# One of a step's five tiles summed by TensorE in a PSUM bank of its own, in the rows stages of a two-layer graph network

### What does this kernel compute?

```python
def _layernorm(x, axis=-1, eps=1e-05):
    m = jnp.mean(x, axis=axis, keepdims=True)
    v = jnp.var(x, axis=axis, keepdims=True)
    return (x - m) / jnp.sqrt(v + eps)

# layer 0: h = (1 + eps) x + segment_sum(x[src], dst); h = relu(batch_norm(h @ W1 + b1)); h = relu(batch_norm(h @ W2 + b2)); returns x + h
# layer 1: h = where(indeg > 0, segment_sum(x[src], dst), x) @ W.T + b; h = batch_norm(relu(h))
x = _layernorm(x + layer0(x), axis=-1)     # = layernorm(2 x + relu(batch_norm(...)))
x = _layernorm(x + layer1(x), axis=-1)
```

### What does the change do?

Tile 2 of each step (`HELD`) is no longer transposed and then added by VectorE. TensorE multiplies the input rows by the identity (in layer 0 by a doubled identity, made once by GpSimd) and accumulates onto that the four blocks of features, as plain float32 matmuls with the identity as the moving operand, in one of two PSUM banks that are set apart. bn_stats reads that bank, and ScalarE scales from it into SBUF, first of its three tiles. The other four tiles turn through six banks in place of eight.

```diff
+    HELD = N_ACT - 1
-    BANKS = 8
+    BANKS = 6
...
+        if layer == 0:
+            doubled = sb("doubled", [P, P])
+            doubled_done = sem("doubled_done")
...
+        def tile_sums(i, u):
+            return i * (U - 1) + u - (u > HELD)
+
+        def held(i):
+            return m.bank(BANKS + i % 2)[0:z.NT, :]
...
-                        nc.scalar.activation(rows[i % RING][:, u, :], rows[i % RING][:, u, :], ACT.Identity,
+                        nc.scalar.activation(rows[i % RING][:, u, :], held(i) if u == HELD else rows[i % RING][:, u, :],
+                                             ACT.Identity,
                                              scale=inverse[i % 2][:, u:u + 1], bias=offset[i % 2][:, u:u + 1]
                                              ).then_inc(norm_act, 1)
...
-                    norms(i, range(N_ACT) if i < LAST else range(U - 2, U - 1))
+                    norms(i, [HELD, *range(HELD)] if i < LAST else range(U - 2, U - 1))
...
+                if layer == 0:
+                    nc.gpsimd.tensor_scalar(doubled[:], m.ident[:], times, None, ALU.mult).then_inc(doubled_done, 1)
...
                     for u in range(U):
                         pe.wait_ge(normed_done, i + 1)
-                        n = i * U + u
-                        if n >= BANKS:
-                            pe.wait_ge(y_done, n - BANKS + 1)
-                        for k in range(z.KD):
-                            last = nc.tensor.transpose(m.bank(n % BANKS)[0:z.NT, k * P:(k + 1) * P],
-                                                       normed[i % 2][:, k, :].rearrange("p (n u) -> p u n", u=U)[:, u, :],
-                                                       m.ident[:])
+                        if u == HELD:
+                            if i >= 2:
+                                pe.wait_ge(norm_act, N_ACT * (i - 2) + 1)
+                            pe.wait_ge(own_in[i], PARTS)
+                            weight = doubled if layer == 0 else m.ident
+                            nc.tensor.matmul(held(i), weight[0:z.NT, 0:z.NT], rows[i % RING][:, u, :], start=True,
+                                             stop=False, skip_group_check=True)
+                            for k in range(z.KD):
+                                last = nc.tensor.matmul(held(i)[:, k * P:(k + 1) * P], columns(k, u), m.ident[:], start=False,
+                                                        stop=k == z.KD - 1, skip_group_check=True)
+                        else:
+                            n = tile_sums(i, u)
+                            if n >= BANKS:
+                                pe.wait_ge(y_done, n - BANKS + 1)
+                            for k in range(z.KD):
+                                last = nc.tensor.transpose(m.bank(n % BANKS)[0:z.NT, k * P:(k + 1) * P], columns(k, u),
+                                                           m.ident[:])
                         last.then_inc(turned, 1)
...
                 def moments(i, u):
-                    dve.wait_ge(y_done, i * U + u + 1)
-                    nc.vector.bn_stats(six[i % 2][:, u, :], rows[i % RING][:, u, :]).then_inc(six_done, 1)
+                    if u == HELD:
+                        dve.wait_ge(turned, i * U + u + 1)
+                    else:
+                        dve.wait_ge(y_done, tile_sums(i, u) + 1)
+                    nc.vector.bn_stats(six[i % 2][:, u, :], held(i) if u == HELD else rows[i % RING][:, u, :]
+                                       ).then_inc(six_done, 1)
...
                     for u in range(U + 2):
-                        if u < U:
+                        if u < U and u != HELD:
                             sums(i, u)
```

More of the change, by code:

```diff
@@ L1328, in _, with columns @@
             def _(pe):
+                if layer == 0:
+                    pe.wait_ge(doubled_done, 1)
                 for i in range(STEPS):
+                    def columns(k, u):
+                        return normed[i % 2][:, k, :].rearrange("p (n u) -> p u n", u=U)[:, u, :]
                     for u in range(U):
                         pe.wait_ge(normed_done, i + 1)
-                        n = i * U + u
-                        if n >= BANKS:
-                            pe.wait_ge(y_done, n - BANKS + 1)
-                        for k in range(z.KD):
-                            last = nc.tensor.transpose(m.bank(n % BANKS)[0:z.NT, k * P:(k + 1) * P],
-                                                       normed[i % 2][:, k, :].rearrange("p (n u) -> p u n", u=U)[:, u, :],
-                                                       m.ident[:])
+                        if u == HELD:
[15 more added lines that the diff above has]
+                                                           m.ident[:])
                         last.then_inc(turned, 1)
@@ L1361, in sums @@
                 def sums(i, u):
-                    n = i * U + u
-                    dve.wait_ge(turned, n + 1)
+                    n = tile_sums(i, u)
+                    dve.wait_ge(turned, i * U + u + 1)
                     nc.vector.scalar_tensor_tensor(rows[i % RING][:, u, :], rows[i % RING][:, u, :], times,
@@ L1393, in _ @@
                 for u in range(U - 2):
-                    last = nc.vector.tensor_scalar(rows[LAST % RING][:, u, :], rows[LAST % RING][:, u, :],
+                    from_ = held(LAST) if u == HELD else rows[LAST % RING][:, u, :]
+                    last = nc.vector.tensor_scalar(rows[LAST % RING][:, u, :], from_,
                                                    inverse[LAST % 2][:, u:u + 1], offset[LAST % 2][:, u:u + 1],
```

### What does the profiler show before the change?

One profiled execution on the slowest core, in us unless ns is written; L12 is line 12 of the kernel. 1 busy time (PEld: TensorE's weight loads), 2 busy tenths in 40 slices (PEclk: granted clock), 3 DMA queues, 4 the chain that ended last, 5 costly groups with the idle time before them and its releaser, 6 DMA issues. The chain is left out here.

```text
span 3108.5 us, 42613 instructions
## 1 busy us (share of the span) xinstructions
PE 2462.9 (79%) x9657; PEld 1591.7 (51%) x9658; DVE 1361.4 (44%) x2153; ACT 948.9 (31%) x1664; POOL 1548.7 (50%) x1729
## 2 busy tenths in 40 slices
PE   4787788777878778798998477786887788888865
PEld 2554455555555445567887444443444444444445
DVE  4444444343434434353333744443444454444538
ACT  2443444333443334345554611001111010110116
POOL 6555555555555555520000455566566666666633
PEclk9989898888888888889999588998998998988986
DMA  7665666565655656524323865566566666666668
GB/s 231 188 187 173 183 180 199 170 188 176 189 174 167 187 171 182 175 94 126 93 92 85 282 180 163 172 183 189 166 178 184 187 180 189 179 178 179 184 167 264
DMA packets 180571, 545.11 MB, mean 175 GB/s; under 512 B 48787, under 2 KB 51178, under 8 KB 175794
## 3 DMA queue, kind: packets, MB, share of 16 engines
q0 software_dynamic: 125120, 410.09, 44.4%
q1 hardware_dynamic: 33880, 78.23, 8.5%
q10 hardware_dynamic: 21544, 56.48, 5.5%
HBM read 493.06 MB, written 51.62 MB: 175 GB/s over the span
## 5 line engine op out<-in xcount | busy, mean ns | idle before, releaser
L796 PE MATMUL psum<-ring,select 128*125 x2600 | 1310.7, 627 | 46.0 <-issue 40.9
L563 POOL DMA_INDIRECT ring<-x_in,staged x782 | 743.5, 951 | 600.0 <-PE psum L796 308.5
L563 POOL DMA_INDIRECT ring<-x_d,staged x782 | 750.1, 959 | 478.7 <-issue 219.5
L796 PEld LDWEIGHTS psum<-ring,select 128*125 128x125 f32 x2600 | 497.8, 198 | 440.1 <-issue 387.9
L781 PE MATMUL psum<-rows_hi,select_r 128*125 128x512 f32 x500 | 371.6, 743 | 200.7 <-DVE rows_lo L662 145.0
L829 PE MATMUL psum<-sumsT_hi,w_hi 128*128 128x250 f32 x1248 | 417.8, 335 | 127.3 <-DVE sumsT_lo L685 63.6
L662 DVE TENSOR_TENSOR rows_lo<-ring,psum 128x512 fp32r<-128x512 f32 x400 | 269.5, 684 | 524.6 <-ACT psum L896 458.9
L894 ACT ACTIVATE rows_hi<-ring 128x512 fp32r x500 | 307.6, 624 | 348.3 <-issue 242.7
L829 PE MATMUL psum<-sumsT_hi,w_lo 128*128 128x250 f32 x1248 | 369.1, 296 | 4.8 <-issue 4.8
L829 PE MATMUL psum<-sumsT_lo,w_hi 128*128 128x250 f32 x1248 | 371.1, 297 | 1.1 <-issue 1.1
L829 PEld LDWEIGHTS psum<-sumsT_hi,w_hi 128*128 128x128 f32 x1248 | 261.4, 209 | 185.1 <-DVE sumsT_lo L685 71.9
(11 more groups left out here) (178 smaller groups left out, 2407.5 us busy)
## 6 DMA issues: line engine op xcount, KB each, us to landing
hidden_d<-of_layer ACTq DMA_DIRECT2D x25, 1000.0 KB
act_f<-hidden_d SPq DMA_DIRECT2D x24, 1000.0 KB
ring<-x_in,staged POOLq DMA_INDIRECT x782
ring<-x_d,staged POOLq DMA_INDIRECT x782
own<-x_in ACTq DMA_DIRECT2D x50, 224.0 KB
own<-x_d ACTq DMA_DIRECT2D x50, 224.0 KB
rows_r<-x_in SPq DMA_DIRECT2D x6, 1120.0 KB
x_d<-rows_r SPq DMA_DIRECT2D x6, 1120.0 KB
```

What stands on the lines that cost most here:

```text
L563: nc.gpsimd.indirect_dma_start(slot(s), None, table, bass.IndirectOffsetOnAxis(ap=staged[:, s:s + 1], axis=0)).then_inc(gathered[s], 16)
L796: whole = nc.tensor.matmul(agg(h), select[h][:, WHOLE_AT.index(p), :], of_chunk(pe, first, place), start=False, stop=n + 1 == WINDOW, skip ...
```

### What were the times without the change?

| what | us |
|---|---|
| time before, median of 3 runs | 3113.9 |
| lowest and highest of them | 3104.89, 3120.74 |
| time of the profiled execution | 3110.19 |
| its span in the profile | 3108.5 |
| rows stage of layer 0, from the first transpose to the last store issued | 1698.8 to about 1767 |
| rows stage of layer 1, from its batch norm constants to the end | 3025.4 to 3108.5 |
| VectorE, sum of one tile (125x512) | 0.68 |
| VectorE, bn_stats of one tile | 0.68 |
| ScalarE, scaling of one tile, from SBUF | 0.80 |

### Did it help?

New time over old: 1.0056, so slower.

The changed kernel takes 3127.89 us (median of 16 runs, 3121.51 to 3142.16), the kernel before 3112.88 us beside it (16 runs, 3094.85 to 3120.74). The ratio is 1.0056, with a 95% interval of 1.0039 to 1.0073: slower by 15 us in the medians, by some 17 by the ratio. The profiled execution took 3130.53 us.

A forecast was written before the change was run, and what follows sets the result against it. The prediction took the rows stages' two-step loop, nearly filled by VectorE, to wait for TensorE's held tile: 5.3 plus 10.4 is 15.7 us, 1.25 more per step, about 24 us over 19 or 20 steps; 3138 us, between 3118 and 3158.

The forecast's parts named there:

- this chain waits at tile 3: Rows stage loop: TensorE's start to the moments' end takes 10.4 us in place of 7.9, the held tile 3.8 of it.
- the one sum that the forecast reckoned as the saving: VectorE in the rows stages: 0.6 us less per step, some 6 us over both stages if TensorE delivered as before.
- That a plain float32 matmul is two instructions and a transpose one: TensorE, held tile: plain matmuls need two instructions of 512 columns and eight of 128, read from the gather's 2600 for 1300.
- The size of the held tile: TensorE, held tile: 3.0 to 5.0 us, likeliest 3.8, against 0.94 for a transposed tile.
- The sum: Rows stage loop: 5.3 us up to TensorE plus 10.4 behind gives 15.7 for two steps, about 24 us over 19 or 20 steps.
- the term per step: Rows stage loop: each step takes 7.9 us, 1.25 more than now.
- TensorE's work in a step: TensorE in the rows stage: its step grows from 4.7 to some 7.6 us, above the present 6.6.
- That the bank apart and the six banks cost nothing: PSUM in the rows stage: the held bank and six banks in place of eight cost nothing beside the longer chain.
- The strongest way to the other side: TensorE at full clock hides weight loads, held tile under 2 us, kernel 3108 us; faster was given 0.04.

### Why was the prediction right, and where it missed?

It forecast 3138 us, slower, within 3118 to 3158. Measured were 3127.89 against 3112.88 us, slower by 0.56% with an interval (0.39 to 0.73%) that lies wholly above 0.

- **The main cause.** A rows stage runs as a loop of two steps. ScalarE makes a step's features only when the moments of the step two before it are done, TensorE turns them, and VectorE sums and takes the moments on which the next features wait. The forecast was that this chain waits at tile 3 for TensorE's work on the held tile, and so it was. The changed kernel puts 3.4 us of TensorE (1.67 for the input rows, 1.71 for the features) ahead of tile 3, where a transposed tile takes 0.9, and the last 3.4 us of VectorE's work in the step begin with tile 3. From TensorE's start to the end of the step's moments it was 7.9 us and became 9.6, so the loop grew from 13.2 to 14.9 us, though VectorE had a sum less in every step.
- **What showed it.** With the held tile turned by transposes alone (its sum then lacks the input rows) the loop took 12.6 us, 0.6 less than before, which is the one sum that the forecast reckoned as the saving, and the kernel 3114.19. Without the pass of the input rows alone it took 13.43 us and the kernel 3116.62. With the same work as in the changed kernel, but behind the four other tiles, it took 12.8 us and the kernel 3115.74. In the changed kernel it was 14.9 us and 3127.89, in the one before 13.2 and about 3112.9. With the held tile behind the others the granted clock was 1.00, too, in place of 0.89; by an estimate from the row pass at either clock (1.67 and 0.93 us) that is 0.7 of the 2.1 us between 14.9 and 12.8, and the order the other 1.3.
- **That a plain float32 matmul is two instructions and a transpose one.** Read before from the gather, 2600 instructions for 1300 matmuls of the program, and so it is: 160 instructions at the plain matmuls of the features for 80 of the program. The Trainium skill, in "FP8 and Floating Point Precision" under "TensorE Precision Notes", says that true FP32 takes four passes through the array; the trace has two instructions for each plain float32 matmul, and the two of 512 columns took 1.09 us together at full clock. By the page's four passes at 2.4 GHz that would be an estimate of 4 x 512 / 2.4 = 853 ns. With the held tile moved to the last place, at a clock of 1.00, the next matmul starts 0.86 us after the pair (3055.38 to 3056.24), so the trace agrees with the estimate; the 1.02 to 1.09 us from the pair's start to its end are longer.
- **The size of the held tile.** The prediction took 3.8 us on TensorE, where 3.38 were measured in the chain. Its parts were 1.0 to 1.9 us for the two instructions of the rows (measured 1.1 to 1.9) and 0.25 to 0.4 for each of the eight short instructions. Measured were 0.2 to 0.22 each (1.61 to 1.73 us for eight, up to the start of the next tile): an instruction of 128 columns costs no more than a transpose's 0.23, and less than the forecast's lower bound of 0.25. The whole tile was sized 0.4 us too high.
- **The sum.** It added up TensorE's start to the end of the moments as 10.4 us and the loop as 15.7; measured were 9.6 and 14.9. Half of the 0.8 is the held tile, the rest small excesses at the first two tiles (2.0 for 2.1), tile 3 (0.78 for 0.9) and VectorE's remainder (3.42 for 3.6). Counted over 19 or 20 steps of 1.25 us it gave 24 us. The traces have 6.5 and 6.6 us from the first to the last features of the two stages, and 1.4 and 2.2 behind them, 16.7 in all, and the measured ratio of 1.0056 is about 17 us. The steps of the sum were the right ones; the term per step, 1.25 us for 0.85, was too large.
- **TensorE's work in a step.** It was said that TensorE's step grows to 7.6 us, above the present 6.6 of the loop, as if its work alone made the loop longer. This step was wrong: TensorE was busy 6.6 us a step in the changed kernel, and 6.2 with the held tile moved to the last place, where a step took 6.4 us. At the length that the held tile has, its place in the order decides whether it costs time. The forecast came out near because its sum went by the chain and not by this.
- **That the bank apart and the six banks cost nothing.** So it was: with both kept and the held tile turned by transposes, the loop ran at 12.6 us, below the 13.2 of before.
- **The strongest way to the other side** was a held tile under 2 us, because a busier TensorE is granted the full clock and hides its weight loads. The clock did rise, from 0.63 and 0.76 in two loops of before to 0.88 and 0.89. But at full clock the tile still took 2.7 us (1.09 and 1.78, a little overlapped), and in the changed kernel's chain it ran at 0.51 to 0.54 in the loop read here and took 3.4.

### What carries over to other kernels?

Moving work to an idle engine is priced by what waits behind it there, not by that engine's idle share: TensorE was busy for 71% of these steps and had room for the work, but only behind the tiles that VectorE was waiting for. Place the costly tile where its consumer has the least left to do, here last of five with one bn_stats behind it, and count instructions, not matmuls: a float32 transpose is one instruction, a plain float32 matmul two, each with its own weight load. Before that, ask what the saving can be at most: one sum of 0.6 us in each of 20 steps is, in this loop, 3 us per stage, and 6 us or 0.2% of the kernel in both, less than its runs can show.

### What did the runs show of the hardware?

**The clock was low in the stretches that came soon after TensorE had stood idle.** With the held tile moved to the last place TensorE was busy 12.4 of 12.8 us, waited 0.28 us for features in every second step, and had a granted clock of 1.00 in three loops one after another. In the changed kernel a loop of two steps has stretches like these (the stretch and its length, then busy us and instructions of TensorE, its weight loads, VectorE, ScalarE and GpSimd, then the granted clock, the DMA share and GB/s):

```profile
3065.70:3067.10 1.40, 1.40 (x9) 1.40 (x8) 1.40 (x3) 0.26 (x1) 1.03 (x6) 1.00 0.78 322
3069.50:3070.80 1.30, 0.00 (x0) 0.00 (x0) 1.27 (x5) 1.30 (x3) 0.72 (x1) 1.00 0.76 268
3070.80:3072.60 1.80, 1.77 (x8) 1.77 (x9) 1.35 (x3) 1.80 (x3) 1.37 (x6) 1.00 0.02 6
3072.60:3074.50 1.90, 1.90 (x5) 0.86 (x5) 1.82 (x4) 1.35 (x4) 0.59 (x3) 0.54 0.51 162
3074.50:3076.20 1.70, 1.70 (x10) 1.70 (x9) 0.25 (x1) 1.70 (x4) 0.00 (x0) 0.51 1.05 337
```

TensorE stood idle for 1.7 us (the second stretch lies in it) and then turned two tiles, and the clock fell to 0.54 (1.2 GHz for most of the stretch). There the two instructions of the input rows took 1.83 us, where they took 1.09 in the step before, at 1.00. In both layers this pass took 1.5 to 1.9 us in the ten steps behind an idle stretch and 1.0 to 1.1 in the ten others. So the waits of this order and the slow row pass came together, and the slow pass lengthened the chain further; no run changed the idle time alone.

**Weight loads seem to set the pace of short float32 passes.** In the timeline of the changed kernel the held tile's eight instructions of 128 columns, the features' plain matmuls, take 1.78 us at a clock of 1.00 (from 3065.58) and 1.92 at 0.51 (from 3074.29; the first and last of the stretches above), so the clock hardly decides them:

```profile
3065.58 1.78 PE L1361 MATMUL psum<-ident,normed_r 128*125 128x128 f32 x8
...
3074.29 1.92 PE L1361 MATMUL psum<-ident,normed_r 128*125 128x128 f32 x8
```

Their loads (LDWEIGHTS, the second of the two rows below) take 310 ns each in the median and never under 289, about 0.22 us apart back to back; they read columns five values apart. The loads of the contiguous identity in the pass of the rows take 183 at best, though up to 330, and two of them can pass in 0.29 us together (from 3064.62):

```profile
L1358 PEld LDWEIGHTS psum<-ring,ident x12: 183/254/330, 3043.2 to 3109.7; 125*125 125x125 f32 x12
...
L1361 PEld LDWEIGHTS psum<-ident,normed_r x160: 289/310/335, 1709.5 to 3111.8; 128*125 128x125 f32 x160
```

The Trainium skill, in "SBUF — State Buffer" under "Door 1: The DMA port swizzle", says that SBUF is read in lines of 16 bytes and that an access pattern which hits a line less than twice pays for it; a step of five float32 values is 20 bytes. The two shortest durations, 289 and 183, fit that, but no run here changed the step alone, so the cause of the longer loads stays open, and that loads and not the matmuls set the pace is an inference from the small effect of the clock.
